# An edge stage's table product as one VectorE instruction, its added vector on ScalarE, and its one-hot rows by a matmul

## The diff under test

The a_dst vector is added to the rectified features by ScalarE (lift, two instructions a step, in place), and VectorE multiplies the whole 128x1024 in one tensor_tensor. One semaphore counts the product instead of two. The one-hot rows come from TensorE: place multiplies 128 rows of small integers (ones, the edge's place q, and q squared in two bf16 parts, in partitions 64 and up of the tile that also holds the edge features) with a constant matrix, so that column n gets 1 - (n - q)^2. It adds to what ps_h holds: the constant for the next step also takes off the step before. ps_h shares a PSUM bank with ps_s, and so place, reduce, add_src, one_hot and leaked wait for each other. one_hot is then one ReLU out of PSUM. The places and squares are stored to DRAM in the node stage (three VectorE instructions and seven stores), where the transposes of the old distances fall away. load_feat brings them with one more transfer for two steps.

```diff
+                    if 36 <= i < 42:
+                        sp.wait_ge(bf_made, 2)
+                        sp.wait_ge(spots_made, 2)
+                        kind, past_ = (i - 36) // 2, i % 2
+                        y = (rel_b[0:SP], sq_parts[0:SP, 0], sq_parts[0:SP, 1])[kind]
+                        to = scr["spots"][past_:past_ + 4 * SP, past_, kind].rearrange("(p d) m q -> p d (m q)", d=4)
+                        sp.dma_start(to, y.rearrange("p (d s) e -> p d (s e)", d=4)).then_inc(spots_out, 16)
+                    if i == 42:
+                        first_past = scr["spots"][0, 1].rearrange("k m q -> (k m q)").unsqueeze(0)
+                        sp.dma_start(first_past, rel_b[0:1].rearrange("p b e -> p (b e)")[:, 0:6 * TG * P]).then_inc(spots_out, 16)
...
-                    if 12 <= i < 12 + 2 * SB and i % 2 == 0:
-                        turn_rows((i - 12) // 2)
...
-                    if 14 <= i < 14 + 2 * SB and i % 2 == 0:
-                        b = (i - 14) // 2
-                        act.wait_ge(turned_, b + 1)
-                        A.activation(edge_rel[:, :, b, :].rearrange("p q t -> p t q"), ps_r[b % 2][:, :, 0:SP], ACT.Copy, scale=-1.0).then_inc(rel_put, 1)
...
+                    elif i == 26:
+                        V.tensor_tensor(sq[0:SP], rel[0:SP, :, 1:GE + 1], rel[0:SP, :, 1:GE + 1], ALU.mult).then_inc(sq_made, 1)
+                    elif i == 27:
+                        dve.wait_ge(sq_made, 1)
+                        V.tensor_copy(sq_parts[0:SP, 0], sq[0:SP]).then_inc(spots_made, 1)
+                    elif i == 28:
+                        dve.wait_ge(spots_made, 1)
+                        V.tensor_tensor(sq_parts[0:SP, 1], sq[0:SP], sq_parts[0:SP, 0], ALU.subtract).then_inc(spots_made, 1)
...
+    n_ = np.arange(WN)
+    hi = 1 - n_ * n_ - (1 - n_ * n_) % 32
+    spot = np.zeros((2, P, 2 * TG, WN), np.float32)
+    spot[0, 0], spot[0, 1] = hi, 1 - n_ * n_ - hi
+    for m in range(2 * TG):
+        spot[:, 64 + m, m] = 2 * n_
+        spot[:, 64 + 2 * TG + m, m] = spot[:, 64 + 4 * TG + m, m] = -1
+    spot[1, 64 + 6 * TG:64 + 12 * TG] = -spot[1, 64:64 + 6 * TG]
+    o["spot"], o["spot_step"] = spot.reshape(2, P, -1)
...
-        ps_s = s.ps("ps_s", [P, GE])
+        ps_sh = s.ps("ps_s", [P, 512])
+        ps_s, ps_h = ps_sh[:, 0:GE], ps_sh[:, GE:2 * GE]
...
                 def load_feat(g):
                     u = g % RP
-                    wait(sp, enc_done, 2 * (g - RP + 1))
-                    sp.dma_start(feat[3:FR, u].rearrange("f a e -> f (a e)"), scr["step_parts"][g].unsqueeze(0).to_broadcast([3, EP, 4 * GE])).then_inc(feat_in[u], 16)
+                    wait(sp, enc_done, min(D, 2 * (g - RP + 1)))
+                    wait(sp, spot_done, 2 * (g - RP + 1 - HS))
+                    if g >= HS:
+                        sp.dma_start(feat[64:64 + 6 * TD, u, :, 0:P], scr["spots"][2 * (g - HS):2 * (g - HS) + 2].rearrange("x c k m q -> (c k m) x q")).then_inc(feat_in[u], 16)
+                    if 2 * g < D:
+                        sp.dma_start(feat[3:FR, u].rearrange("f a e -> f (a e)"), scr["step_parts"][g].unsqueeze(0).to_broadcast([3, EP, 4 * GE])).then_inc(feat_in[u], 16)
...
                 def encode(d):
-                    pe.wait_ge(feat_in[d // 2 % RP], 16 * (d // 2 // RP + 1))
-                    wait(pe, enc_made, d)
+                    pe.wait_ge(feat_in[d // 2 % RP], feat_due(d // 2))
+                    wait(pe, rect_made, d)
...
                     pe.wait_ge(table_in[u], 32 * (d // RL + 1))
-                    for c in range(2):
-                        wait(pe, prod_made[c], d)
+                    wait(pe, prod_made, d)
...
                         wait(pe, sc_made, w)
-                    for c in range(2):
-                        pe.wait_ge(prod_made[c], d + 1)
+                    pe.wait_ge(prod_made, d + 1)
+                    wait(pe, hote_made, d - LAG + 2)
...
                 def add_src(w):
                     pe.wait_ge(awin_made, min(D, KW * (w + 1)))
+                    wait(pe, hote_made, KW * (w + 1) - LAG + 1)
...
+                def place(d):
+                    g, x = d // 2 + HS, d % 2
+                    pe.wait_ge(feat_in[g % RP], feat_due(g))
+                    wait(pe, hote_made, d)
+                    wait(pe, sc_made, min(NW, (d + LAG - 2) // KW))
+                    fresh = d == 0 or (d + LAG - 2 < D and (d + LAG - 2) % KW == 0)
+                    PE.matmul(ps_h, feat[:, g % RP, x, 0:P], spot[:, 0 if fresh else 1, :], start=False, stop=True, skip_group_check=True).then_inc(spot_done, 1)
+
                 encode(0)
                 encode(1)
+                pe.wait_ge(spot_set, 2)
                 for tau in range(D + LAG + 1):
                     w, k = win(tau)
                     if tau < D:
@@ -1764,10 +1795,14 @@
                         if tau <= D:
                             reduce(tau - 1)
                         add_src(w - 1)
+                        if 0 <= tau - LAG + 1 < D:
+                            place(tau - LAG + 1)
                     if tau + 2 < D:
                         encode(tau + 2)
                     if k > 0 and tau <= D:
                         reduce(tau - 1)
+                    if 0 <= tau - LAG + 1 < D and not (k == 0 and 0 < w <= NW):
+                        place(tau - LAG + 1)
...
-                    A.activation(enc[:, d % 3], ps_f[:], ACT.Relu).then_inc(enc_made, 1)
+                    A.activation(enc[:, d % 3], ps_f[:], ACT.Relu).then_inc(rect_made, 1)
+
+                def lift(d):
+                    act.wait_ge(rect_made, d + 1)
+                    for c in range(2):
+                        last = A.activation(enc[:, d % 3, c, :], enc[:, d % 3, c, :], ACT.Identity, bias=a_dst[:, c:c + 1])
+                    last.then_inc(enc_made, 1)
...
                     act.wait_ge(x_done, w + 1)
+                    wait(act, spot_done, min(D, KW * (w + 1) - LAG + 2))
...
                 def one_hot(d):
-                    w, k = win(d)
-                    if k == 0:
-                        act.wait_ge(relw_in[w % 2], 16 * (w // 2 + 1))
+                    act.wait_ge(spot_done, d + 1)
                     wait(act, summed[1], d - 2)
-                    for m in range(TD):
-                        A.activation(hot_e[:, d % 3, m, :], keep["iota_row"][:, 0:WN], ACT.Abs, bias=rel_w[:, w % 2, k * TD + m:k * TD + m + 1]).then_inc(dist_made, 1)
-                    act.wait_ge(dist_made, TD * (d + 1))
-                    A.activation(hot_e[:, d % 3], hot_e[:, d % 3], ACT.Relu, scale=-1.0, bias=one[:, 0:1]).then_inc(hote_made, 1)
-
+                    A.activation(hot_e[:, d % 3].rearrange("p m n -> p (m n)"), ps_h, ACT.Relu).then_inc(hote_made, 1)
+
+                act.wait_ge(c_in, 16 * 8)
...
                     if k == 0 and 0 < w <= NW:
+                        if 0 <= tau - LAG + 1 < D:
+                            one_hot(tau - LAG + 1)
                         leaked(w - 1)
...
-                    if 0 <= tau - LAG + 1 < D:
+                    if 0 <= tau - LAG + 1 < D and not (k == 0 and 0 < w <= NW):
                         one_hot(tau - LAG + 1)
+                    if tau + 2 < D:
+                        lift(tau + 2)
...
                 def multiply(d):
                     dve.wait_ge(enc_made, d + 1)
-                    for c in range(2):
-                        dve.wait_ge(spread[c], d + 1)
-                        V.scalar_tensor_tensor(out=enc[:, d % 3, c, :], in0=enc[:, d % 3, c, :], scalar=a_dst[:, c:c + 1], in1=ps_d[:, c, :],
-                                               op0=ALU.add, op1=ALU.mult).then_inc(prod_made[c], 1)
+                    dve.wait_ge(spread[0], d + 1)
+                    dve.wait_ge(spread[1], d + 1)
+                    V.tensor_tensor(enc[:, d % 3], enc[:, d % 3], ps_d[:], ALU.mult).then_inc(prod_made, 1)
```

More of the change, by code:

```diff
@@ L247, in stage_start @@
         flags = s.sb("flags", [P, SB, 2])
-        edge_rel = s.sb("edge_rel", [P, SP, SB, TG])
+        sq = s.sb("sq", [P, SB, GE])
+        sq_parts = s.sb("sq_parts", [P, 2, SB, GE], BF16)
         edge_idx = s.sb("edge_idx", [P, SP, SB, TG], I32)
@@ L302, in stage_start @@
         turned_ = s.sem("turned")
-        rel_put = s.sem("rel_put")
+        sq_made = s.sem("sq_made")
+        spots_made = s.sem("spots_made")
+        spots_out = s.sem("spots_out")
         idx_put = s.sem("idx_put")
@@ L361, in _ @@
                 sp.wait_ge(w_laid, 16 * 12)
+                sp.wait_ge(spots_out, 16 * 7)
             @block.gpsimd
@@ L398, in _ @@
                 pool.dma_start(scr["edge_idx"], edge_idx[:].rearrange("p q b t -> p (q b t)")).then_inc(stored, 16)
-                pool.wait_ge(stored, 16 * 5)
+                pool.wait_ge(stored, 16 * 4)
             @block.tensor
@@ L429, in turn_rows @@
                 def turn_rows(b):
[L430 to L435, removed]
+                    pe.wait_ge(src_made, b + 1)
```

(44 more changed lines are left out.)

15 lines of the change are left out of this document (4 added, 11 removed).

## What the kernel has to compute

```python
h = (x @ W.T).reshape(n, H, D)
src, dst = (edge_index[0], edge_index[1])
h_src = h[src]
h_dst = h[dst]
alpha = jnp.einsum('ehd,hd->eh', h_src, a_src) + jnp.einsum('ehd,hd->eh', h_dst, a_dst)
enc = jax.nn.relu(edge_attr @ edge_W.T + edge_b).reshape(-1, H, D)
alpha = alpha + jnp.sum(enc * h_dst, axis=-1)
alpha = jnp.where(alpha >= 0, alpha, 0.2 * alpha)
amax = jax.ops.segment_max(alpha, dst, num_segments=n)
ex = jnp.exp(alpha - amax[dst])
denom = jax.ops.segment_sum(ex, dst, num_segments=n)
attn = ex / jnp.maximum(denom[dst], 1e-10)
out = jax.ops.segment_sum(h_src * attn[..., None], dst, num_segments=n)
```

## Where the time went without the edit

| | before |
|---|---|
| time, median of 3 runs | 4273.98 us (4271.87 to 4283.24) |
| the profiled execution | 4272.5 us, span 4270.3 us, mean granted clock 0.954 |
| TensorE busy | 3495.2 us, 82% |
| VectorE busy | 2788.0 us, 65% |
| ScalarE busy | 2161.4 us, 51% |
| GpSimd busy | 1775.6 us, 42% |
| product with a_dst added (line 1923) | x904, 632.6 us |
| first and last start of that line | 906.0 and 3082.0 us |
| edge stage, 1500 to 2500 us | TensorE 724, VectorE 818, ScalarE 621, GpSimd 600 us busy |

### One profiled run, no edit

How to read it: one execution, slowest core, us unless ns; L and a number is a source line. 1 busy time by engine, 2 the same in 40 slices (tenths; PEclk the granted TensorE clock), 3 DMA queues, 4 the chain that set the end, 5 groups by cost and what they waited for, 6 DMA issues and landing times. The chain is left out here.

```text
span 4270.3 us, 73701 instructions
## 1 busy us (share of the span) xinstructions
PE 3495.2 (82%) x21975; PEld 1735.9 (41%) x21975; DVE 2788.0 (65%) x5414; ACT 2161.4 (51%) x5896; POOL 1775.6 (42%) x1851
## 2 busy tenths in 40 slices
PE   7999888867777677777777777777779999999999
PEld 5333322223333333333333333333346666666666
DVE  7777555558888888888888888888863333333333
ACT  3555455526666666666666666666633333333332
POOL 2555566545565556666656565555500000000000
PEclk9999999979999999999999999999967999999999
DMA  6555577766666666666666666666521000000000
GB/s 201 159 168 173 189 244 258 231 205 192 196 193 189 191 196 194 193 192 199 191 193 189 197 193 194 187 194 195 155 62 69 9 1 9 9 9 0 9 9 9
DMA packets 387332, 623.97 MB, mean 146 GB/s; under 512 B 82504, under 2 KB 258087, under 8 KB 386736
## 3 DMA queue, kind: packets, MB, share of 16 engines
q1 hardware_dynamic: 289410, 355.73, 26.1%
q0 software_dynamic: 90464, 252.97, 21.0%
q10 hardware_dynamic: 7104, 11.01, 0.8%
HBM read 521.26 MB, written 98.17 MB: 145 GB/s over the span
## 5 line engine op out<-in xcount | busy, mean ns | idle before, releaser
L1695 POOL DMA_INDIRECT s_rows<-scratch_src_rows,s_idx_w x1356 | 1305.7, 963 | 897.1 <-issue 349.2
L1797 ACT ACTIVATE s_enc<-s_ps_f 128x1024 f32<-128x1024 f32 x452 | 459.1, 1016 | 622.4 <-DMA scratch_step_parts<-m_e_parts 466.8
L1753 PE MATMUL s_ps_a<-s_rows,s_hot_e 128*64 128x264 f32 x3616 | 533.4, 416 | 276.3 <-issue 110.3
L1923 DVE SCALAR_TENSOR_TENSOR s_enc<-s_enc,s_a_dst,s_ps_d 128x512 f32<-128x512 f32 x904 | 632.6, 740 | 33.6 <-DMA m_ef<-in_edge_f,kn_tcol_i 17.7
L2369 DVE SCALAR_TENSOR_TENSOR kx_y_all<-e_ps_o,kx_gate,kx_y_all 128x256 f32 (+1 forms) x392 | 173.6, 480 | 684.5 <-PE e_ps_o L2424 684.5
L1998 DVE TENSOR_TENSOR ke_sums<-s_ps_a,ke_sums 128x264 f32 x904 | 385.2, 426 | 284.2 <-remote 207.5
L2005 DVE TENSOR_TENSOR s_rows<-s_rows,s_ps_x 128x1024 f32<-128x1024 f32 x452 | 546.3, 1209 | 16.5 <-issue 8.7
L1866 ACT ACTIVATE s_hot_e<-k_iota_row,s_rel_w 128x64 f32<-128x64 f32 x1808 | 480.4, 339 | 1.8 <-PE s_ps_a L1753 1.8
L1753 PEld LDWEIGHTS s_ps_a<-s_rows,s_hot_e 128*64 128x64 f32 x3616 | 252.2, 142 | 508.0 <-issue 354.1
L1707 PE MATMUL s_ps_f<-s_feat,k_w_rows 128*128 128x512 bf16 x904 | 285.7, 399 | 187.8 <-ACT s_enc L1797 130.6
L2383 ACT ACTIVATE ke_sums<-e_ps,kx_b,kx_g 128x448 f32<-128x448 f32 x224 | 162.0, 723 | 513.4 <-PE e_ps L2403 513.4
(11 more groups left out here) (278 smaller groups left out, 4582.5 us busy)
## 6 DMA issues: line engine op xcount, KB each, us to landing
s_table<-scratch_dst_parts SPq DMA_DIRECT2D x904, 96.0 KB
s_rows<-scratch_pre_rows SPq DMA_DIRECT2D x113, 528.0 KB
s_relb<-scratch_rel_rows SPq DMA_DIRECT2D x226, 256.0 KB
scratch_pre_rows<-kn_x_all SPq DMA_DIRECT2D x57, 528.0 KB
scratch_pre_rows<-n_rows SPq DMA_DIRECT2D x56, 528.0 KB
s_rows<-scratch_src_rows,s_idx_w POOLq DMA_INDIRECT x1356
s_feat<-scratch_step_parts SPq DMA_DIRECT2D x226, 54.0 KB
s_pen_w<-scratch_pen_rows SPq DMA_DIRECT2D x228, 48.1 KB
```

Source lines behind the costliest of these rows:

```text
L1695: pool.indirect_dma_start(out=rows[:, d % R, m, :], out_offset=None, in_=scr["src_table"], in_offset=bass.IndirectOffsetOnAxis(ap=idx_w[:, ...
L1753: last = PE.matmul(ps_a[t * WN:(t + 1) * WN, sub, 0:SRC_W], hot_e[:, d % 3, 2 * sub + t, :], rows[:, d % R, 2 * sub + t, :], start=True, s ...
L1797: A.activation(enc[:, d % 3], ps_f[:], ACT.Relu).then_inc(enc_made, 1)
L1923: V.scalar_tensor_tensor(out=enc[:, d % 3, c, :], in0=enc[:, d % 3, c, :], scalar=a_dst[:, c:c + 1], in1=ps_d[:, c, :], op0=ALU.add, op1=A ...
```

## Timing with the edit

The edit hardly moved the run time (+0.40%).

The changed kernel takes 4294.23 us (median of 11 runs, 4284.40 to 4301.03) against 4276.23 us for the kernel before (11 runs). The ratio is 1.0040, 95% interval 1.0028 to 1.0052: 0.4% slower. Forecast were 4193 us, in a range from 4145 to 4262.

The account below looks back on a forecast made before the run. The prediction took VectorE's queue to bound the edge stage: 4274 us less 86 us gives 4188, with a few microseconds put back for once-a-window waits, 4193 us. Range 4145 to 4262 us, 8 times in 10.

Parts of the forecast that it names:

- That multiplication: Edge stage, VectorE's queue: one plain product for two removes 0.19 us a step, 86 us over 452 steps.
- the largest piece: Edge stage: VectorE's largest single idle, 101.6 us before the additions into the sums, with a remote releaser.
- The new waits around one_hot: Edge stage: reduce and add_src wait for one-hot, 0.3 us a step, 136 us, about 4410 us; chance of slower 0.12.
- the place matmul, the new one_hot and their waits: Edge stage: TensorE's idle holds the added matmul; the place and one_hot loop is two steps ahead, counted as nothing.
- ScalarE's additions: Edge stage, ScalarE: two added 128x512 additions, estimated at 0.68 us each, 1.36 us a step.
- That zero: Node stage: three wide VectorE operations and seven small stores gained, eight turns lost, counted as zero.
- the product's duration: Edge stage, VectorE: one plain 128x1024 product takes 1.209 us like the weighing, replacing two products of 1.40 us a step.
- TensorE's and ScalarE's new work: Edge stage: TensorE's idle holds one more bf16 matmul of 256 columns; ScalarE reaches about 3.3 us in a 4.6 us step.
- The one-hot ReLU: Edge stage, ScalarE: the 128x256 ReLU stays, with 508 ns at 256 elements.

## Looking back

### Why the prediction was wrong

The prediction held VectorE to be the bound of the edge stage, because it was busy for 818 of 1000 us, more than any other engine, and no large wait of it named an instruction. It took 0.19 us a step off its queue and multiplied by 452 steps: 86 us. **That multiplication is the step that failed.** With the plain product alone, a_dst left out, the kernel before took 4265.5 us against 4270.4 (ratio 0.9985, 0.9970 to 0.9999): 5 us of the 86. VectorE's idle time before its additions into the sums grew from 133 to 184 us in 1000, more than the 38 us of busy time it had lost. A queue that is busy for 82% of a stretch is idle for 18% of it, 182 us here. The prediction named the largest piece, 101.6 us before the additions with a remote releaser, and passed over it.

**The cause of the missing gain: the gathers of source rows on GpSimd, with their transfers, hold the edge stage back.** With the source rows loaded for the first 15 steps only and then reused, and nothing else changed, the kernel took 3941.9 us against 4316.7 (ratio 0.9128, 0.9099 to 0.9157). A step fell from 4.81 to 4.03 us, and VectorE was busy for 958 of 1000 us. The rows themselves weren't late: ScalarE's copy out of them, the first to read them, was never idle for them before. Nor was GpSimd full: it was busy for 600 of 1000 us. What lies in between, by the traces, are late signals of TensorE: the lag between the modelled end of an aggregation and its semaphore is 1.35 us in the median with gathers and 14 ns without. VectorE, ScalarE and GpSimd wait for these signals, so taking work from one of them only lengthens its wait. That the gathers cost the time is shown by taking them away; that they cost it by these signals is a reading, since no run made the signals late or prompt with the gathers as they are.

The Trainium skill, page Perfetto Trace Analysis, section "Per-instruction lifecycle: what the profiler-reported window actually captures", says that the end of a matmul in a trace is an estimate, and that an acknowledgement and the travel of the semaphore follow behind it, outside the profiled window. The traces agree that a signal can come long after the modelled end; that the gap is 14 ns in one kernel and 1.35 us in the other is theirs alone.

What the rivals gave, each against the kernel before:
- Bytes moved: with the table rows and places no longer reloaded the rate fell from 193 to 126 GB/s, and the time by 13 us (ratio 0.9968, 0.9952 to 0.9984). The plain product on top of that gave 12 us.
- TensorE's work: without four of its matmuls a step, 185 us of its busy time, the time fell by 36 us by the ratio (0.9916, 0.9894 to 0.9937), while the granted clock went from 0.96 to 0.91. With the columns of both float32 products halved it fell by 7 us, but there the clock went to 0.79 and TensorE's busy time only from 724 to 693 us in 1000, so that this run tests little. The plain product on top of it gave 16 us. TensorE has a share, not the lead.
- The clock: without the gathers it was 1.00 and not 0.96, which made the matmuls of the aggregation 3% shorter (396 and 409 ns), where a step got 16% shorter.
- The new waits around one_hot, the prediction's own way to the other side: reduce waited 23 us in 1000 for ScalarE's one-hot rows after the change, 0.11 us a step. The prediction priced it at 0.3 us. With the old product in the changed kernel the edge stage took 2248.6 us against 2229.5, so the place matmul, the new one_hot and their waits cost up to 19 us by themselves, where the prediction counted nothing; that execution was 17.5 us slower than the median of its kernel. The plain product with ScalarE's additions took 22 us off again, and the edge stage ended 3 us shorter than before. The stages are single executions; by the medians of the whole kernels the plain product gave some 23 us there.

So the saving of 86 us came out as 5 us in the kernel before, as 12 and 16 us with other work taken away beside it, and as some 23 us in the changed kernel, where up to 19 us of new cost stood against it.

**Why it is slower and not the same: the node stage.** The prediction set three VectorE operations and seven stores against eight turns that fall away, and counted zero. That zero is the second term that failed: the stage took 119.5 us and had taken 99.5, and in another run with the same node stage 123.6. The whole kernel is 18 us slower by its medians. ScalarE's copies of source rows, 1.1 us apart before, waited 3 to 6 us each for earlier stores of source rows to land, 19.7 us in all where it had been 4.1. With the new stores issued by GpSimd the stage still took 113.6 us, and the whole 4284.9 us against 4270.4 (ratio 1.0031, 1.0018 to 1.0044). So up to 6 us came from standing in SyncE's queue between the other stores, which is little more than the 4 us between two runs of the same stage. The other 14 remain with whichever engine issues them; that they are the transfers' own cost is likely, since VectorE's queue ended only 2.4 us later, but the stage wasn't run without them.

What was right: the product's duration (1.209 us forecast, 1213 ns measured), ScalarE's additions (0.68 us forecast, 716 ns; two of them 1.33 us, 1.36 forecast), and that TensorE's and ScalarE's new work leaves both idle time: they are busy for 777 and 630 us in 1000. The one-hot ReLU was counted as unchanged at 508 ns and took 383 ns out of PSUM, so ScalarE's work came to 3.03 us a step and not 3.3.

What stays open: whether GpSimd's instructions or the transfers that they start hold TensorE's signals back, and why gathers at the same rate leave most signals prompt in the mixing stage (median 15 ns). The run without gathers took both away, and also the plain loads that bring every fourth step's rows. Whether VectorE's 0.19 us a step would show once the gathers are gone wasn't tried; with VectorE busy for 96% there, it should, but that is an argument.

### What to carry to other kernels

Before a saving on the busiest engine is multiplied by the number of steps, its idle time has to be explained to the last tenth: an engine that is busy for 82%, with waits whose releaser is "remote", hasn't been shown to be the bound. Compare the start of a waiting instruction with the modelled end of the matmul that it waits for; where they are a microsecond apart and the waiting engine was free, neither engine's own work explains the wait, and the cheapest test is to take each engine's load away in turn with stale data and see which one moves the time. And stores added to a stage whose copies already wait for a short ring of stores can lengthen it, even when every engine has room: here seven stores, with three VectorE operations, came with 20 us.

### What the runs showed of the hardware

- While GpSimd issued indirect gathers of 128 rows, 0.95 us each and 0.3 us apart, TensorE's semaphore signals came in bunches and late after the modelled ends of their matmuls (for the aggregation 1.35 us in the median, nine in ten within 3.04 us); without gathers 14 ns. Signals of VectorE and ScalarE came 9 to 12 ns after their instruction's end in the same trace, where it kept them. In the mixing stage of the same trace, with gathers at the same rate, the median was 15 ns, and 29% were over 200 ns late.
- Less work for TensorE came with a lower granted clock: halved columns, 0.79 in the edge stage against 0.96, a mix of the levels 1.2 and 2.4 GHz; four matmuls a step less, 0.91; without gathers, with fewer pauses, 1.00. The Trainium skill, page TensorE: Matmul & The Clock Gate, section "A second HAM failure mode: psum-queue depth-cycling", names short idle times between groups of matmuls as the cause of swings between two levels in another kernel. The traces agree as far as that the clock here is a mix of two levels; no run changed the pauses alone, so none shows that they are the cause.
- The combine stage took 126 or 134 us with the same instructions, by whether one spell of 13.7 us at the upper clock fell into it.
